# A hybrid attention, state-space and MLP block: wider rows for dt's products, narrower selectors, a later X+U

### Which function is being tuned?

```python
xc = silu(conv(xp))
x_dbl = xc @ x_proj_w.T
dt = softplus(x_dbl[..., :16] @ dt_proj_w.T + dt_proj_b)     # 16 -> 512 channels
Bm, Cm = x_dbl[..., 16:32], x_dbl[..., 32:48]
dA = exp(dt_t[..., None] * A)                                # 512 channels x 16 states
h = h * dA + (dt_t * u_t)[..., None] * B_t[:, None, :]
y = einsum('bds,bs->bd', h, C_t)
...
x = x + mamba_mixer(rmsnorm(x), ...)
x = x + silu(rmsnorm(x) @ mlp_w1.T) @ mlp_w2.T
# around it: x = x + block_b(layernorm(x))
```

### What does the change do?

The weights of dt and their input tile get 128 partitions, cleared to zero once ahead of the loop, and only the first 16 are ever written afterwards; the products read all 128. DTR moves out of the shared arena into a tile of its own. The selector tile holds one column for each state, and the product reads it 128 times with a stride of zero. The addition of U to X on GpSimd waits also until the next batch's front rows are normalised (semaphore fxn, 8 tiles).

```diff
-        dtw = sb("dtw", [DR, DI])
+        dtw = sb("dtw", [P, DI])
...
-        sel = sb("sel", [3 * 2 * DS, 2 * DS, P], BF16)
+        sel = sb("sel", [3 * 2 * DS, 2 * DS], BF16)
+
+        DTR = sb("DTR", [P, T])
...
-        DTR = view(16400, T)
...
-                 (dtw[:, :], dtw_in),
+                 (dtw[0:DR, :], dtw_in),
...
             def _(sp):
+                sp.wait_ge(pre["zero"], 2)
                 for dst, src in loads:
...
-                nc.vector.tensor_copy(sel[:, :, :], stage[0:3 * 2 * DS])
+                nc.vector.tensor_copy(sel[:, :], stage[0:3 * 2 * DS, :, 0])
...
+            @block.gpsimd
+            def _(pool):
+                nc.gpsimd.memset(dtw[:, :], 0.0).then_inc(pre["zero"], 1)
+                nc.gpsimd.memset(DTR[:, :], 0.0).then_inc(pre["zero"], 1)
...
             pool.wait_ge(S("R"), 2 * NT)
+            pool.wait_ge(S("fxn"), NT)
             nc.gpsimd.tensor_tensor(X[:, :, :], X[:, :, :], U[:, :, :], ALU.add).then_inc(S("xu"), 1)
...
-                MM(bank(DT_BANK[n]), dtw[:, tile(j)], DTR[0:DR, half(th)], start=True, stop=True)\
+                MM(bank(DT_BANK[n]), dtw[:, tile(j)], DTR[:, half(th)], start=True, stop=True)\
                     .then_inc(S("dtp"), 1)
+            def selector(s):
+                return sel[:, s:s + 1].to_broadcast([3 * 2 * DS, P])
+
...
-                    ins = MM(bank(6 + ss), sel[:, SP2 * sg + ss, :], BCP[:, half(th)], start=True, stop=True)
+                    ins = MM(bank(6 + ss), selector(SP2 * sg + ss), BCP[:, half(th)], start=True, stop=True)
...
-                            ins = MM(bank(c_bank(ss)), sel[:, DS + SP2 * sg + ss, :], BCP[:, half(th)],
+                            ins = MM(bank(c_bank(ss)), selector(DS + SP2 * sg + ss), BCP[:, half(th)],
                                      start=True, stop=True)
```

More of the change, by code:

```diff
@@ L213, in build @@
         pcd = nc.dram_tensor("pieces_scratch", [2, H, PIECES, DH, T], BF16, kind="Internal").ap()
-        pre = {n: ctx.enter_context(nc.semaphore("pre_" + n)) for n in ("load", "dve", "act", "pe", "pool")}
+        pre = {n: ctx.enter_context(nc.semaphore("pre_" + n)) for n in ("load", "dve", "act", "pe", "pool", "zero")}
         stage = view(0, 2 * DS * P).rearrange("p (s m) -> p s m", s=2 * DS)
```

### Where does the old version spend its time?

One profiled execution on the slowest core, in us unless ns is written; L12 is line 12 of the kernel. 1 busy time (PEld: TensorE's weight loads), 2 busy tenths in 40 slices (PEclk: granted clock), 3 DMA queues, 4 the chain that ended last, 5 costly groups with the idle time before them and its releaser, 6 DMA issues. The chain is left out here.

```text
span 9802.8 us, 98275 instructions
## 1 busy us (share of the span) xinstructions
PE 7878.8 (80%) x31796; PEld 3811.3 (39%) x31796; DVE 7618.6 (78%) x11589; ACT 4259.3 (43%) x7991; POOL 4330.9 (44%) x2631
## 2 busy tenths in 40 slices
PE   5788787887978878788887878878788787887977
PEld 2343343433434334343343434434343243432434
DVE  5787977779687696876878778787787877878777
ACT  2535435254442543525435254353534535345353
POOL 1451825418154271632726336262361724518245
PEclk8898998989989898898989889899898988989989
DMA  3020020200202002020020200102011020100202
GB/s 78 1 51 3 5 49 1 52 1 9 45 0 53 1 9 45 0 53 1 13 41 0 53 1 22 32 0 53 1 28 26 0 53 1 38 15 5 49 1 52
DMA packets 265191, 229.93 MB, mean 23 GB/s; under 512 B 26947, under 2 KB 237635, under 8 KB 264531
## 3 DMA queue, kind: packets, MB, share of 16 engines
q1 hardware_dynamic: 264678, 223.50, 10.6%
HBM read 151.60 MB, written 70.25 MB: 23 GB/s over the span
## 5 line engine op out<-in xcount | busy, mean ns | idle before, releaser
L639 POOL TENSOR_TENSOR arena<-arena 128x1024 f32<-128x1024 f32 x1024 | 2435.6, 2389 | 1312.4 <-DVE arena L1041 862.4
L778 ACT ACTIVATE PS<-arena,Aneg 128x512 f32<-128x512 f32 x2048 | 1410.5, 691 | 1628.1 <-DVE XNT L1081 883.6
L704 ACT ACTIVATE arena<-PS 128x512 f32<-128x512 f32 (+3 forms) x3072 | 1286.9, 508 | 861.4 <-PE PS L1249 856.9
L1363 PE MATMUL PS<-XNT,identf 128*128 128x512 f32 x2048 | 1012.2, 618 | 320.9 <-POOL XNT L622 320.9
L948 DVE TENSOR_REDUCE pm<-PS 128x1 f32<-128x512 f32 (+3 forms) x1728 | 1051.2, 663 | 271.5 <-PE PS L1228 169.6
L601 POOL TENSOR_SCALAR_AFFINE_SELECT arena<-arena 128x512 f32<-128x512 f32 x512 | 329.6, 644 | 2063.6 <-ACT arena L704 2063.6
L1225 PE MATMUL PS<-arena 96*128 96x512 bf16 (+3 forms) x3072 | 1105.5, 385 | 106.3 <-PEq L1447 49.4
L1363 PE MATMUL PS<-arena,identf 128*128 128x512 f32 x2048 | 1025.6, 625 | 161.9 <-DVE arena L1057 161.9
L1249 PE MATMUL PS<-arena 99*128 99x512 bf16 (+3 forms) x3072 | 894.5, 332 | 5.9
L1348 PE MATMUL PS<-arena,sel 96*128 96x512 bf16 x1664 | 513.7, 391 | 389.0 <-DVE arena L1057 319.5
L686 ACT ACTIVATE XNT<-PS 128x512 f32<-128x512 f32 x320 | 187.4, 597 | 1335.2 <-PE PS L1184 1334.5
(11 more groups left out here) (143 smaller groups left out, 13086.2 us busy)
## 6 DMA issues: line engine op xcount, KB each, us to landing
pieces_scratch<-arena SPq DMA_DIRECT2D x816, 64.0 KB
arena<-pieces_scratch SPq DMA_DIRECT2D x68, 384.0 KB, 10.0
arena<-pieces_scratch SPq DMA_DIRECT2D x85, 256.0 KB, 10.5
arena<-in_x SPq DMA_DIRECT2D x17, 1024.0 KB, 5.6
U<-in_x SPq DMA_DIRECT2D x17, 1024.0 KB, 5.6
arena<-pieces_scratch SPq DMA_DIRECT2D x136, 128.0 KB, 10.2
out<-X SPq DMA_DIRECT2D x64, 256.0 KB, 5.7
arena<-pieces_scratch SPq DMA_DIRECT2D x17, 768.0 KB
```

The lines of the kernel that those rows point to most:

```text
L639: nc.gpsimd.tensor_tensor(DB[:, n % 2], DTU[:, j, half(th)].unsqueeze(1).to_broadcast([P, SP2, TH]), BB[:, SP2 * sg:SP2 * (sg + 1), :], AL ...
L704: A(PT[s % len(PT)][:, hh, 0:w], bank(t_bank(n))[:, 0:w], ACT.Exp, scale=DH ** -0.5)\
L778: A(bank(da_bank(m)), DT[:, j, half(th)], ACT.Exp, scale=Aneg[:, j, SP2 * sg + ss:SP2 * sg + ss + 1]).then_inc(S("dA"), 1)
L1363: ins = MM(bank(4 + jt % 2), identf[:, :], HS[k % len(HS)][:, ss, :], start=False, stop=sg == NSG - 1 and ss == SP2 - 1)
```

### How long did it take before?

| | |
|---|---|
| median of 3 runs | 9802.93 us (9801.65 to 9804.7) |
| the profiled execution: time, span | 9804.51 us, 9802.8 us |
| TensorE (PE) busy | 7878.8 us, 80% |
| VectorE (DVE) busy | 7618.6 us, 78% |
| GpSimd (POOL) busy | 4330.9 us, 44% |
| ScalarE (ACT) busy | 4259.3 us, 43% |
| mean granted TensorE clock | 0.909 |

### What was predicted before the run?

No single engine was taken to bound the kernel; each batch of about 604 us has stages with different limits. 16 x (2.6 + 5.1) = 123 us off 9802.9 gave 9680 us, range 9635 to 9765.

### What happened to the run time?

Faster: a run takes 1.6% less time than it did.

The changed kernel took 9643.02 us, the median of 4 runs (9640.39 to 9645.2); the kernel before, run beside it, took 9803.77 us (9801.65 to 9804.7). The ratio is 0.9837, with a 95% interval of 0.9821 to 0.9852: 160.75 us less, some 10 us in each of the 16 batches.

What follows compares the result with a forecast made beforehand.

Steps and rivals of the forecast that it cites:

- The addition, forecast 5.1 us a batch: MLP stage: with X+U after the eight normalisations, VectorE's hold-up, TensorE's wait and its slow passes go, about 5.1 us.
- 3.55 forecast for the wait: MLP stage: TensorE waits 3.55 us for the eight normalisations beside GpSimd's addition, and this wait goes.
- dt's products, forecast 2.6 us a batch: Products of dt on 128 rows: full clock lets the second exponential start about 2.6 us earlier.
- zero rows would do: Products of dt: rows of zeros count as activity and keep TensorE at full clock, given 70%.
- ScalarE becomes the limit: Products of dt: once the 16 passes shrink from 11.11 to about 7 us, ScalarE's work bounds the stage.
- the count of ScalarE's work: Products of dt: eight evacuations and two exponentials of 1.91 us, counted through to a gain of about 2.6 us.
- The two terms: Per batch, 2.6 us from the products of dt and 5.1 us from X+U in the MLP, times 16.
- the way to a slower kernel: Selector loads of a repeated column slow each of 136 spreads by some 0.1 us, clock stays low: about 9940 us; slower 0.04.
- Hidden loads and no effect: Selectors: repeated-column weight loads stay hidden behind products; the smaller copy and two memsets at the start about cancel.

### Why was the prediction right, and by how much its terms were off?

The main cause of the 160.75 us is two stalls that ended in every batch. The larger: GpSimd's addition of U to X held up VectorE's normalisations in the MLP. With its start put behind them, and nothing else changed, the kernel took 9695.34 us, 106.7 less. The smaller: dt's products fed only 16 rows and lost the TensorE's full clock. With 128 rows (and the selectors narrowed, which alone changed nothing: 9801.29 us against 9802.01) but the addition in its old place, it took 9750.01 us, 52.0 less. With the whole change but for the rows, which were 16 again, it took 9694.61 us. The two parts sum to 158.7 us.

**The addition, forecast 5.1 us a batch, measured 5.37.** The forecast was that the addition blocks VectorE, that the TensorE waits behind it and then runs below full clock, and that all of it goes. It did: the MLP's stretch fell from 50.29 to 44.92 us and its clock rose from 0.97 to 1.00. The TensorE's idle time in it went from 3.53 us to nothing (3.55 forecast for the wait), and its busy time from 46.76 to 44.92, so the slow clock had cost 1.84 us where the forecast had 1.5. That the block is the addition itself was shown by cutting it to one column in its old place: 9695.63 us and the same 44.92. One number in the trace of before tells how it blocks (duration in ns, least, median and most, of the 136 normalisations that are made ahead for the next batch, 8 a batch):

```profile
L828 DVE TENSOR_SCALAR arena<-arena,mv,rstd x136: 398/402/4237, 53.0 to 9694.1; 128x256 f32<-128x256 f32 x136
```

The median is 402 ns and the longest 4237. In each of the 16 batches it is the first of the eight that lasts this long (4220 to 4237 ns): it is held until the addition ends, and the other seven run at their usual pace. In the kernel after, the most is 414. The Trainium skill, page "SBUF — State Buffer", section "Who interferes with whom", says that VectorE and GpSimd share a pair of ports, which whichever starts first holds for a whole instruction, and that a tensor_scalar can need the pair while an operation with at most one SBUF input outside the two-port modes does not. The trace agrees: in the second batch of the kernel before the addition started at 1229.34 us and ended at 1233.86, and the first normalisation, which reads and writes SBUF, ran from 1229.77 to about 1234.0. In the kernel after, the later addition left operations with one operand in PSUM at 0.69 us.

**dt's products, forecast 2.6 us a batch, measured 3.24.** Right were the cause, that zero rows would do (forecast at 70%), and that ScalarE becomes the limit. The passes took 7.03 us, as forecast (about 7). The term was too small in the count of ScalarE's work, of which the forecast gives only the outcome. Once ScalarE is the limit, the four evacuations ahead of the second exponential take 2.40 us together, 0.60 each; a pair of them took 1.50 us before, 0.75 each, and at that pace the gain would be 0.6 us smaller, 2.6. The forecast does not lay its count out, so this reading of it fits the number and is not shown. One row was misread: the forecast says that the products ahead and behind feed 112 or 128 rows. These are from the second batch of the kernel before, first ahead, then behind (stationary operand as rows*columns, then moving operand):

```profile
956.59 5.13 PE L1295 MATMUL PS<-arena,xpw 128*112 128x512 f32 x10 [0.38 <-DVE arena L991]
974.44 1.01 PE L1312 MATMUL PS<-arena,sel 96*128 96x512 bf16 x2 [1.68 <-DVE arena L1029]
```

The products ahead feed 128 rows, and 112 is the number of their columns; those right behind feed 96, and then 128. The comparison with 16 holds all the same. That the rows decide was shown from both sides: with 128 rows all 256 passes took 592 or 593 ns, though the stretch ahead had a mean clock of 0.85; with 16 rows, and everything else as changed, the median was 1052 ns and the clock 0.61, though the stretch ahead had 1.00. Only 16 and 128 rows were tried, so how many are enough stays open. The Trainium skill, page "TensorE: Matmul & The Clock Gate", section "What's actually happening", has the clock set by how busy the TensorE has been recently. If busy time alone decided, these products would have kept full clock with 16 rows as with 128, since they follow each other without a break in both kernels. They did not (1052 ns against 592), so here the measurement decides.

**What the sum left out: the clock of the other stages.** The two terms were taken as the whole, 16 x (2.6 + 5.1) = 123 us. In a steady batch five untouched stretches moved as well, by -1.66 us in sum: the in-projection took 20.60 us in place of 21.30, with its clock at 1.00 in place of 0.97, and the attention 140.24 in place of 139.00. The larger terms give 8.61 x 16 = 138 us, these shifts the remaining 23 (1.66 x 16 would be 27, but the first two batches were 3.3 us longer together than the steady ones). The shifts came with the later addition, whose run gained 21 us more than its MLP stretch explains, and hardly with the rows: in that run the other stretches of the ninth batch moved by 0.16 us in sum. Why the clock of stages that nobody changed moves with the addition stays open. The measured time is 37 us below the forecast of 9680: about 15 us because both terms were larger (8.61 for 7.7 a batch), and 23 us because this third term was put at nothing. The range, 9635 to 9765 us, held the time with 8 us to spare; that its width covered a term that nobody had counted is in part luck.

**The selectors and the way to a slower kernel.** Hidden loads and no effect were forecast, and measured: 98 and 103 ns a load, as before. The danger named, slow loads of a repeated column, did not arise.

### What carries over to other kernels?

Look for an instruction whose longest duration is many times its median: here 4237 ns beside 402 named the stall at once, and the engine that ran beside it was its cause. A long GpSimd operation that nobody waits for is not free while VectorE works from SBUF to SBUF on the path; put it beside work that reads one operand from PSUM, as here. And where the TensorE is busy without a break and its granted clock still falls, look at how many rows its products feed: rows of zeros kept the clock here, and cost 5 ns a pass (592 ns, where the fastest passes on 16 rows took 587). The gain of such a change is not the gain of the TensorE: the passes got 4.08 us shorter and the stage 3.25, as ScalarE became the limit.

### What was not expected of the hardware?

The gains came in nearly equal steps. From the trace, the distance between the starts of two batches, once steady, was 604.16 us before and with the selectors alone, 600.75 with the rows and the addition in its old place, 597.33 with the later addition alone, with the short one, and with everything but the rows, and 593.92 with everything (594.98 and 596.21 for its first two). Each is repeated from batch to batch to within 0.1 us. The steps are 3.41, 3.42 and 3.41 us, while the stages touched gave 3.25 (rows) and 5.37 (addition, two steps, 6.83). So what a stage gives and what the kernel gets back are not the same number. The difference lies in the clock of stages that the change left alone, so a batch seems to settle where its pattern of clock changes repeats. That is read from seven traces and argued; no run varied it by itself, and why the attention is 1.24 us longer at the same mean clock stays open.
